# Half of the probability transposes on VectorE with quadrant moves by DMA, float32 value products on column halves, masked copies of 1024 columns

## The chip, the cores and the metric

The kernel runs on one core of one Trainium2 chip. The metric is device time in microseconds (us) of one execution, lower is better.

## The reference

The input `x` has 4096 rows of 512. Layer 0 is a masked attention of 8 heads of 64 over all 4096 nodes: `h = relu(layernorm(x))` gives the queries, keys and values are inputs of their own. Layer 1 is a mean over the first 64 neighbours of each row and two linear maps. What the change touches is layer 0:

```python
def _L0_gnn_ref(x1, x2, v, adj):
    q = x1.reshape(n, HEAD_SIZE, -1).transpose(1, 0, 2) * SCALE
    k = x2.reshape(n, HEAD_SIZE, -1).transpose(1, 0, 2)
    vv = v.reshape(n, HEAD_SIZE, -1).transpose(1, 0, 2)
    scores = jnp.einsum('hnd,hmd->hnm', q, k)
    scores = jnp.where(adj > 0, scores, NEG_FILL)
    attn = jax.nn.softmax(scores, axis=-1)
    out = jnp.einsum('hnm,hmd->hnd', attn, vv)
```

All is float32.

## The kernel before, in words

`build` has three stages. `attention_inputs` normalises `x`, turns it and stores the queries as 128 steps (`q_scr`), and prepares the keys and values of head 0. `attention` does the 8 heads. `aggregate` does layer 1, and the change leaves it alone.

The attention has 128 **steps**: one step is one head and 256 rows (two row blocks `b` of 128), 16 steps to a head. Two steps make a pair (`p`), and `a` is 0 or 1 within the pair. Every engine walks the same list of **slots**, 16 to a step (`CPS`), and does in slot `i` what several helper conditions give it; nothing but semaphores ties the engines together, and each engine keeps the written order. Work that belongs to a step comes later in the list by a lag: `T_LAG` for the transposes, `L_LAG` for the low halves, `V_LAG` for the products with the values.

One slot holds:

- TensorE, scores (L405): two matmuls of 512 columns into one bank of `ps` (two banks in turn). Products are made float32-exact from float32r operands: keys are stacked as high and low part on the 128 partitions, the queries come as a high and a low pass.
- VectorE, mask (`masked`, L722, called at L476): adds the mask of 512 columns to the scores, writes them to `pr[a][b]` and keeps the maximum. After 8 of them it reduces the maxima (L480).
- ScalarE, exponential (L531): `pr` in place, pieces of 1024 columns with their sums, 8 to a step, in odd slots.
- TensorE, transposes (L416): four 128x128 blocks of `pr` through the identity into `pt2`, 256 keys by 256 rows; 16 such groups to a step.
- ScalarE (L522) copies the group out as float32r `pt_hi`, VectorE (L499) takes the rest into `pt_lo`.
- TensorE, values (L434): for each of the two key blocks one product with `pt_hi` and one with `pt_lo`, 256 columns each, stationary operand `v_st` of 128 columns (64 high, 64 low), accumulated in `po`.

At the end of a step ScalarE copies `po` out (L537), TensorE folds high and low parts (L444), VectorE sums and inverts the denominators (L486, L488) and ScalarE scales (L545).

SyncE (SP) has the queue of DMAs `ahead` (L570): per step two masks of 1 MB (L557; in head 0 the stores of the masks instead, L157), two halves of the next queries (L562), the store of one result (L567). GpSimd (POOL) splits the queries (L623, L625), loads the adjacency in head 0 (L143), and in `split_part` (L630) reads, splits and stores the keys and values of the next head, which `next_head` (L683) loads.

Of the kernel before, what the change touches and what calls it, by code (L numbers as in the profile page):

```python
# [31 lines left out]
EV = 8  # L32
T_LAG = CPS + 3
L_LAG = T_LAG + 1
V_LAG = T_LAG + 3
# [10 lines left out]
CPL, UPL = CPB // KL, UPS // KL  # L46
KW, VW = N // KC, NB // KC
assert UPS == CPS and UPS % EV == 0 and KC == CPB == SPH // 2
# [14 lines left out]
def build(nc, x, adj, x2t, v, wnb_t, bnb, wline_t, bline, out):  # L63
# [6 lines left out]
    v_scr = nc.dram_tensor("v_scr", (H - 1, P, NB, P), FR).ap()  # L70
    with ExitStack() as kernel_ctx:
# [3 lines left out]
        with ExitStack() as ctx:  # L75
# [3 lines left out]
            with ExitStack() as phase:  # L79
                layer_1 = [(wnb_t.rearrange("(k p) c -> p k c", p=P), weights[:, 0]),  # L80
                           (wline_t.rearrange("(k p) c -> p k c", p=P), weights[:, 1]),
                           (bnb, biases[:, 0, :]), (bline, biases[:, 1, :])]
                attention(nc, phase, common, adj, x2t, v, q_scr, mask_scr, k_scr, v_scr, att_scr, layer_1)
# [8 lines left out]
def shared_tensors(nc, ctx, weights):  # L92
# [10 lines left out]
    c.v_st = sb("v_st", [P, NB, P], FR)  # L103
# [8 lines left out]
    c.s_khi, c.s_ksplit, c.s_vhi, c.s_vsplit = (sem(f"s_{n}") for n in ("khi", "ksplit", "vhi", "vsplit"))  # L112
# [10 lines left out]


def split_values(pool, c, dst, raw, n):

    pool.tensor_copy(dst[:, :, 0:DH], raw).then_inc(c.s_vhi, 1)
    pool.wait_ge(c.s_vhi, n + 1)
    pool.tensor_tensor(dst[:, :, DH:], raw, dst[:, :, 0:DH].bitcast(F32), ALU.subtract).then_inc(c.s_vsplit, 1)
# [31 lines left out]
def attention_inputs(nc, ctx, c, x, adj, x2t, v, q_scr, mask_scr):  # L161
# [20 lines left out]
    v_raw = sb("v_raw0", [P, NB, DH], F32)  # L182
# [8 lines left out]
    s_v0 = [sem(f"s_v0{g}") for g in range(LK)]  # L191
# [11 lines left out]
    with nc.Block() as block:  # L203
# [39 lines left out]
        def _(act):  # L243
# [4 lines left out]
            values = v.rearrange("(t p) c -> p t c", p=P)  # L248
            for g in range(LK):
                blocks = slice(g * NB // LK, (g + 1) * NB // LK)  # L250
                act.dma_start(v_raw[:, blocks], values[:, blocks, 0:DH]).then_inc(s_v0[g], 16)
# [22 lines left out]
        def _(pool):  # L274
# [20 lines left out]
            pool.wait_ge(c.s_ksplit, KC)  # L295
            for q in range(KC):
                if q % (KC // LK) == 0:
                    pool.wait_ge(s_v0[q * LK // KC], 16)
                blocks = slice(q * VW, (q + 1) * VW)
                split_values(pool, c, c.v_st[:, blocks], v_raw[:, blocks], q)  # L300
# [21 lines left out]
def attention(nc, ctx, c, adj, x2t, v, q_scr, mask_scr, k_scr, v_scr, att_scr, layer_1):  # L322
# [9 lines left out]
    def sem(name):  # L332
# [6 lines left out]
    v_raw = sb("v_raw", [P, VW, DH], F32)  # L339
    k_part = sb("k_part", [P, KW], FR)  # L340
    v_part = sb("v_part", [P, VW, P], FR)
    q_raw = sb("q_raw", [P, 2, ROWS], F32)
    q_st = sb("q_st", [P, 2, 2, ROWS], FR)
    pt_hi = sb("pt_hi", [P, EV, 2, ROWS], FR)
    pt_lo = sb("pt_lo", [P, EV, 2, ROWS], FR)
    o_sb = sb("o_sb", [P, 2, ROWS], F32)
    att_sb = sb("att_sb", [P, 2, RB, DH], F32)
    cmax = sb("cmax", [P, 2, RB, CPB], F32)
# [10 lines left out]
    s_qk, s_pv, s_msk, s_max, s_exp, s_t, s_hi, s_lo, s_o, s_fold, s_den, s_rden, s_att = (  # L359
        sem(f"s_{n}") for n in ("qk", "pv", "msk", "max", "exp", "t", "hi", "lo", "o", "fold", "den", "rden", "att"))  # L360
# [3 lines left out]
    s_kraw, s_vraw, s_kout, s_vout = (sem(f"s_{n}") for n in ("kraw", "vraw", "kout", "vout"))  # L364
# [8 lines left out]
    def part(p, i, lag):  # L373


        n = SLOTS * p + i - lag
        there = not isinstance(p, int) or 0 <= n < STEPS * UPS
        g = (i - lag) % SLOTS
        return n, g // UPS, g % UPS, g, there

    def slots(eng, slot):

        for i in range(SLOTS):
            slot(0, i)
        with eng.Fori(1, PAIRS) as p:
            for i in range(SLOTS):
                slot(p, i)
        for i in range(V_LAG + 4):
            slot(PAIRS, i)

    with nc.Block() as block:
        @block.tensor
        def _(pe):
            def slot(p, i, head=None):

                n, a, k, g, there = part(p, i, 0)
                if there:
# [5 lines left out]
                    ge(pe, s_msk, n - SBK + 1)  # L403
                    for half in range(2):
                        last = pe.matmul(ps[:, g % SBK, :], q_st[:, a, half, b * P:(b + 1) * P],  # L405
                                         c.k_st[:, ck * CW:(ck + 1) * CW], start=half == 0, stop=half == 1)
                    last.then_inc(s_qk, 1)
                n, a, u, g, there = part(p, i, T_LAG)
                if there:
                    if u % (UPS // PIECES) == 0:  # L410

                        pe.wait_ge(s_exp, exp_count(p, i, T_LAG, u // (UPS // PIECES)))
                    ge(pe, s_lo, n - TBK + 1)
                    for m in range(2):
                        for b in range(RB):
                            last = pe.matmul(pt[:, g % TBK, m, b * P:(b + 1) * P],  # L416
                                             pr[a][b][:, (2 * u + m) * P:(2 * u + m + 1) * P],
                                             c.ident[:, :], is_transpose=True, start=True, stop=True)
                    last.then_inc(s_t, 1)
                n, a, u, g, there = part(p, i, V_LAG)  # L420
                if there:
                    e = g % EV
                    if u == 0:

                        ge(pe, s_att, step_count(p, i, V_LAG) - 1)
                    if head is not None and i >= V_LAG and u % UPL == 0:
                        pe.wait_ge(s_v[u // UPL], 16 * head)
                    if head is not None and i == SLOTS - 1:
                        for g in range(u // UPL + 1, KL):
                            pe.wait_ge(s_v[g], 16 * head)  # L430
# [737 lines left out]
```

## Time and profile before

| | |
|---|---|
| time, median of 3 runs | 3849.21 us (3848.87 to 3849.38) |
| the profiled execution's own time | 3850.93 us |
| its span in the profile | 3849.3 us |
| mean granted TensorE clock | 0.989 of full speed (2.4 GHz) |
| first and last score product (L405) | 118.9 us and 3004.4 us |
| TensorE, VectorE, ScalarE, GpSimd busy | 96%, 89%, 70%, 15% of the span |
| DMA moved | 506.49 MB, mean 132 GB/s |
| queue of SP and ACT (q1) | 150912 packets, 388.56 MB, 29.2% of 16 engines |

Stages by time: inputs to about 115 us, attention from there to about 3030 us (head 0, in which the masks are made, ends near 455 us), layer 1 after it. A matmul's busy time is modelled and matmuls are pipelined, so the pace of TensorE is read from the distance between starts. In timeline rows the first two columns are the start and the length in us, and merged rows end in their count.

### The profile page before, as it was taken

Reading aid. Unit: us, or ns where it says so; the run is one execution under the profiler, and the core shown is the slowest. Engines: PE = TensorE matmul, PEld = TensorE weight load, DVE = VectorE, ACT = ScalarE, POOL = GpSimd, SP = SyncE. Lnnn points to the kernel's source line nnn. Section 1 sums busy time; section 2 is a strip of 40 time slices with the busy share of each in tenths; the row PEclk is TensorE's granted clock in tenths of the full one; section 3 lists DMA queues with packets and bytes.
Section 4 is the critical chain, followed back from the end, with each engine's and each line's share of the span. In section 5 each row is a group of like instructions: output and inputs, shape, how many; then the busy total and the mean of one; then the engine's idle time right before and its main releaser. Section 6 shows DMA issues by size and latency. Waiting matters only on the chain. (4 is left out here: it accounts for less than half of the span.)

```text
span 3849.3 us, 85692 instructions
## 1 busy us (share of the span) xinstructions
PE 3699.7 (96%) x24832; PEld 3162.8 (82%) x24832; DVE 3426.3 (89%) x7544; ACT 2710.8 (70%) x4916; POOL 569.2 (15%) x894
## 2 busy tenths in 40 slices
PE   2799999999999999999999999999999899799999
PEld 1588899989998999899989989999999544577777
DVE  3699999999999999999999999999999666899996
ACT  2587788888888888888888888888888522444443
POOL 2122221121122112112221121221000000000000
PEclk9899999999999999999999999999999999899999
DMA  8888753344334333433443344334222233222221
GB/s 222 224 210 203 218 156 127 116 151 135 125 129 157 133 115 134 150 127 125 136 155 120 125 143 142 120 130 153 103 106 85 60 107 101 80 98 98 98 87 60
DMA packets 192263, 506.49 MB, mean 132 GB/s; under 512 B 57312, under 2 KB 98272, under 8 KB 155104
## 3 DMA queue, kind: packets, MB, share of 16 engines
q1 hardware_dynamic: 150912, 388.56, 29.2%
q0 software_dynamic: 36864, 114.32, 12.2%
q10 hardware_dynamic: 4448, 3.15, 0.4%
q8 instruction: 19, 0.31, 0.0%
q14 instruction: 20, 0.16, 0.0%
HBM read 443.02 MB, written 96.47 MB: 140 GB/s over the span
## 5 line engine op out<-in xcount | busy, mean ns | idle before, releaser
L522 ACT ACTIVATE pt_hi<-pt 128x512 fp32r<-128x512 f32 x2048 | 1216.8, 594 | 538.1 <-PE pt L416 521.7
L722 DVE CUSTOM_DVE_ANT_0 pr<-ps,mask 128x512 f32<-128x512 f32 x2048 | 1408.5, 688 | 160.0 <-PE ps L405 72.6
L499 DVE TENSOR_TENSOR pt_lo<-pt,pt_hi 128x512 fp32r<-128x512 f32 x2048 | 1402.6, 685 | 5.4 <-ACT pt_hi L522 5.3
L405 PE MATMUL ps<-k_st,q_st 128*128 128x512 f32 x4096 | 1302.2, 399 | 17.1 <-POOL q_st L625 9.5
L416 PEld LDWEIGHTS pt<-ident,pr 128*128 128x128 f32 x8192 | 1018.8, 140 | 274.8 <-ACT pr L531 0.9
L434 PE MATMUL po<-pt_hi,v_st 128*128 128x256 f32 x4096 | 1227.7, 322 | 8.4 <-DVE pt_lo L499 8.2
L416 PE MATMUL pt<-ident,pr 128*128 128x128 f32 x8192 | 1227.3, 272 | 0.7 <-ACT pr L531 0.7
L531 ACT ACTIVATE pr<-pr,nmax 128x1024 f32<-128x1024 f32 x1024 | 1168.7, 1141 | 14.0 <-DVE nmax L480 14.0
L434 PE MATMUL po<-pt_lo,v_st 128*128 128x256 f32 x4096 | 1058.8, 281 | 0.0
L434 PEld LDWEIGHTS po<-pt_hi,v_st 128*128 128x128 f32 x4096 | 774.0, 189 | 10.2 <-DVE pt_lo L499 10.0
L434 PEld LDWEIGHTS po<-pt_lo,v_st 128*128 128x128 f32 x4096 | 782.0, 191 | 0.0
L405 PEld LDWEIGHTS ps<-k_st,q_st 128*128 128x128 f32 x4096 | 631.6, 190 | 27.6 <-DVE cmax L722 14.9
L1125 PE MATMUL p_o<-y_hi,keep_t 128*128 128x512 f32 x1024 | 412.1, 402 | 0.3 <-ACT keep_t L1089 0.3
L1125 PE MATMUL p_o<-y_lo,keep_t 128*128 128x512 f32 x1024 | 400.6, 391 | 0.0
L1089 ACT ACTIVATE keep_t<-p_k 128x1024 fp32r<-128x1024 bf16 x128 | 131.4, 1026 | 265.9 <-PE p_k L1114 265.8
L623 POOL CAST q_st<-q_raw 128x256 fp32r<-128x256 f32 x128 | 52.1, 407 | 1687.7 <-DMA q_raw<-q_scr 1285.3
L1046 DVE TENSOR_TENSOR_SCAN seen<-edge 128x4096 bf16<-128x4096 bf16 x32 | 278.1, 8692 | 20.2 <-ACT edge L761 9.2
L948 PE MATMUL pl<-weights,ht 128*128 128x512 f32 x512 | 228.6, 600 | 0.0
L1125 PEld LDWEIGHTS p_o<-y_hi,keep_t 128*128 128x128 f32 x1024 | 192.9, 188 | 38.5 <-ACT keep_t L1089 0.5
L1125 PEld LDWEIGHTS p_o<-y_lo,keep_t 128*128 128x128 f32 x1024 | 192.9, 188 | 37.6
L531 ACT ACTIVATION_READ_ACCUMULATOR pr<-pr,nmax 128x1 f32 x1024 | 195.2, 191 | 0.0
L948 PEld LDWEIGHTS pl<-weights,ht 128*128 128x128 f32 x512 | 95.4, 191 | 110.1 <-issue 108.5
(83 smaller groups left out, 1972.0 us busy)
## 6 DMA issues: line engine op xcount, KB each, us to landing
mask<-mask_scr SPq DMA_DIRECT2D x225, 1024.0 KB, 5.0
weights<-in_adj POOLq DMA_DIRECT2D x32, 1024.0 KB, 9.6
mask_scr<-mask SPq DMA_DIRECT2D x64, 512.0 KB, 5.0
weights<-mask_scr SPq DMA_DIRECT2D x31, 1024.0 KB, 5.4
q_raw<-q_scr SPq DMA_DIRECT2D x256, 64.0 KB, 4.5
k_raw<-in_x2t POOLq DMA_DIRECT2D x112, 128.0 KB, 3.1
k_scr<-k_part POOLq DMA_DIRECT2D x56, 256.0 KB, 2.8
v_scr<-v_part POOLq DMA_DIRECT2D x56, 256.0 KB, 2.3
```

The lines of the kernel that those rows point to most:

```text
L405: last = pe.matmul(ps[:, g % SBK, :], q_st[:, a, half, b * P:(b + 1) * P], c.k_st[:, ck * CW:(ck + 1) * CW], start=half == 0, stop=half == 1)
L416: last = pe.matmul(pt[:, g % TBK, m, b * P:(b + 1) * P], pr[a][b][:, (2 * u + m) * P:(2 * u + m + 1) * P], c.ident[:, :], is_transpose=Tru ...
L434: last = pe.matmul(po[:, a, 0:ROWS], c.v_st[:, 2 * u + m, :], src[:, e, m, :], start=(u == 0 and m == 0 and s == 0), stop=(u == UPS - 1 an ...
L499: dve.tensor_tensor(pt_lo[:, e], pt[:, g % TBK], pt_hi[:, e].bitcast(F32), ALU.subtract)\
L522: act.activation(pt_hi[:, e], pt[:, g % TBK], ACT.Copy).then_inc(s_hi, 1)
L531: act.activation(pr[a][b][:, cols], pr[a][b][:, cols], ACT.Exp, bias=nmax[:, a, b:b + 1], accum_out=rsum[:, a, b, piece:piece + 1]).then_i ...
L623: pool.tensor_copy(q_st[:, a, 0, :], q_raw[:, a, :]).then_inc(s_qhi, 1)
L722: return dve.tensor_tensor_reduce(out=out, in0=scores, in1=mask, scale=1.0, scalar=LOWEST, op0=ALU.add, op1=ALU.max, accum_out=top)
L948: last = pe.matmul(dst[:, b, :], ht[:, b, k, :], weights[:, n, k, :], start=k == 0, stop=k == KB - 1)
L1046: dve.tensor_tensor_scan(seen[:, :], edge[b][:, :], edge[b][:, :], 0.0, ALU.add, ALU.max)\
L1089: act.activation(keep_t[:, g % 2], p_k[:, g % 2], ACT.Copy).then_inc(s_kt, 1)
L1125: last = pe.matmul(p_o[:, i, :], keep_t[:, g % 2, m, :], y[:, G * g + m, :], start=(g == 0 and m == 0 and s == 0), stop=(g == NG - 1 and m ...
```

## The change

**Keys 0 to 2047 of each row ("x half")** are no longer turned by TensorE. VectorE transposes `pr` in place in 32x32 blocks, 1024 columns at a time (4 instructions to a step). Then SP issues 32 DMAs per step, each moving a block of 32 partitions by 512 float32 (64 KB) from one partition quadrant of `pr` to another of the new tile `ptx`. **Keys 2048 to 4095 ("t half")** go through TensorE and ScalarE as before, 8 groups to a step, but the copy stays float32 (`pt_sb`), and there is no low part: L499 is gone.

**The value products** are float32 matmuls with 64 stationary columns. The x half accumulates into partitions 0 to 63 of `po`, the t half into 64 to 127, in turn, in four bursts of 8 products to a step (32 products of 256 columns instead of 64). The fold gives 64 columns instead of 128.

**The mask** is applied to 1024 columns at once: `ps` has two buffers of two banks, 8 instructions to a step instead of 16. The score products are the same.

**The values** are no longer split: POOL's split, its reads and its stores of the values are gone; the host lays `v` out in the order of the bursts, and `v_st` (64 columns per key block) is loaded straight from the input.

Lags in slots: exponentials from 9, VectorE's transposes at 11, 13, 19 and 21, TensorE's at 24, 26, ... 38, bursts at 29, 33, 37 and 41, fold at 44.

```diff
-EV = 8
-T_LAG = CPS + 3
-L_LAG = T_LAG + 1
-V_LAG = T_LAG + 3
+QUADS = P // 32
+XPIECES = PIECES // 2
+QW = XPIECES * PW // QUADS
+TG = 2
+TGS = N // 2 // P // TG
+TRING = 4
+BURSTS = 4
+BK = N // 2 // P // BURSTS
+QPP = QUADS // XPIECES
+X_DONE = 16 * QPP * QUADS
+X_LAG = CPB + 1
+T_LAG = 3 * CPB
+V_LAG = T_LAG + 5
+DEN_LAG = T_LAG + 2
+O_LAG = V_LAG + 4 * BURSTS - 2
+FOLD_LAG = O_LAG + 1
+ATT_LAG = O_LAG + 3
...
-    SBK, TBK = 2, 4
-    ps = psum("ps", [P, SBK, CW])
-    pt = psum("pt2", [P, TBK, 2, ROWS])
+    ps = psum("ps", [P, 2, PW])
+    pt = psum("pt2", [P, 2, TG, ROWS])
...
+                for w in range(BURSTS):
+                    q, a, there = step_at(p, i, V_LAG + 4 * w)
...
+                    if w == 0:
+                        ge(pe, s_att, 2 * p + q - 1)
+                        for b in range(RB):
+                            for piece in range(XPIECES):
+                                pe.wait_ge(s_xld[a][b][piece], X_DONE * p + X_DONE * ((q - a) // 2 + 1))
...
+                    pe.wait_ge(s_pt, 2 * TGS * p + TGS * q + 2 * w + 2)
+                    for m in range(BK):
+                        x = BK * w + m
+                        pe.matmul(po[0:DH, a, 0:ROWS], c.v_st[:, 2 * BK * w + m, :],
+                                  ptx[:, a, :, 32 * x:32 * x + 32], start=x == 0, stop=x == BURSTS * BK - 1)
+                        last = pe.matmul(po[DH:P, a, 0:ROWS], c.v_st[:, 2 * BK * w + BK + m, :],
+                                         pt_sb[:, (2 * w + m // TG) % TRING, m % TG, :],
+                                         start=x == 0, stop=x == BURSTS * BK - 1)
                     last.then_inc(s_pv, 1)
...
+                for b in range(RB):
+                    for piece in range(XPIECES):
+                        q, a, there = step_at(p, i, X_LAG + CPB * b + 2 * piece + 2)
+                        if there:
+                            cols = slice(piece * PW, (piece + 1) * PW)
+                            dve.wait_ge(s_expx, 8 * p + 4 * q + 2 * b + piece + 1)
+                            dve.transpose(pr[a][b][:, cols], pr[a][b][:, cols]).then_inc(s_xt, 1)
...
-                    dve.tensor_tensor(pt_lo[:, e], pt[:, g % TBK], pt_hi[:, e].bitcast(F32), ALU.subtract)\
-                        .then_inc(s_lo, 1)
...
+            def move_quadrants(p, a, b, piece):
+
+                sp.wait_ge(s_xt, 8 * p + 4 * a + 2 * b + piece + 1)
+                passed(sp, s_sp_passed)
+                if b == 0 and piece == 0:
+                    ge(sp, s_pv, 8 * p + 4 * a - 4)
+                for quad in range(piece * QPP, (piece + 1) * QPP):
+                    for r in range(QUADS):
+                        sp.dma_start(ptx[32 * quad:32 * quad + 32, a, QUADS * b + r, :],
+                                     pr[a][b][32 * r:32 * r + 32, quad * QW:(quad + 1) * QW])\
+                            .then_inc(s_xld[a][b][piece], 16)
```

In SP's order for a step, each row block has its mask DMA first, then (second block) the store of a result, then its 16 moves; the two query loads close the step. The first burst of a step waits for all 32 moves of the step.

## Rows read from the trace of the kernel before

**Rows 1.** The page, part 1: busy us, share of the span, instructions.

```profile
PE 3699.7 (96%) x24832; PEld 3162.8 (82%) x24832; DVE 3426.3 (89%) x7544; ACT 2710.8 (70%) x4916; POOL 569.2 (15%) x894
```

**Rows 2.** Timeline of TensorE over one slot of head 3.

```profile
1504.54 0.63 PE L405 MATMUL ps<-k_st,q_st 128*128 128x512 f32 x2
1505.01 0.60 PE L416 MATMUL pt<-ident,pr 128*128 128x128 f32 x4
1505.36 0.36 PE L434 MATMUL po<-pt_hi,v_st 128*128 128x256 f32 x1
1505.56 0.28 PE L434 MATMUL po<-pt_lo,v_st 128*128 128x256 f32 x1
1505.68 0.28 PE L434 MATMUL po<-pt_hi,v_st 128*128 128x256 f32 x1
1505.80 0.28 PE L434 MATMUL po<-pt_lo,v_st 128*128 128x256 f32 x1
1505.92 0.62 PE L405 MATMUL ps<-k_st,q_st 128*128 128x512 f32 x2
```

**Rows 3.** Waits, 1200 to 2200 us: us in total, times, longest us.

```profile
DVE pr L722 <- PE ps L405: 24.1, 47, 1.1
...
PEld ps L405 <- DVE cmax L722: 2.3, 3, 0.9
```

**Rows 4.** Timeline of SP's queue, two steps of head 3.

```profile
1521.88 0.33 SPq L557 DMA_DIRECT2D mask<-mask_scr  x1
1522.41 1.14 SPq L562 DMA_DIRECT2D q_raw<-q_scr  x2
1523.74 0.43 SPq L567 DMA_DIRECT2D att_scr<-att_sb  x1
...
1544.92 1.14 SPq L562 DMA_DIRECT2D q_raw<-q_scr  x2
```

**Rows 5.** The same view at the start of the attention.

```profile
114.72 2.48 SPq L562 DMA_DIRECT2D q_raw<-q_scr  x4
```

**Rows 6.** Timeline of TensorE's weight loads in layer 1, float32 products of 512 columns.

```profile
3129.78 0.19 PEld L948 LDWEIGHTS pl<-weights,ht 128*128 128x128 f32 x1 [0.24 <-issue]
...
3130.21 0.19 PEld L948 LDWEIGHTS pl<-weights,ht 128*128 128x128 f32 x1 [0.24 <-issue]
3130.64 0.19 PEld L948 LDWEIGHTS pl<-weights,ht 128*128 128x128 f32 x1 [0.24 <-issue]
```

**Rows 7.** The line L948 by itself: durations in ns, min/median/max.

```profile
L948 PE MATMUL pl<-weights,ht x512: 592/592/1061, 3044.7 to 3286.7; 128*128 128x512 f32 x171
```

**Rows 8.** Groups by line and shape, 1200 to 2200 us (busy us, mean ns | idle before).

```profile
L722 DVE CUSTOM_DVE_ANT_0 pr<-ps,mask 128x512 f32<-128x512 f32 x711 | 489.9, 689 | 57.8 <-PE ps L405 24.1
L499 DVE TENSOR_TENSOR pt_lo<-pt,pt_hi 128x512 fp32r<-128x512 f32 x712 | 487.9, 685 | 0.0
...
L522 ACT ACTIVATE pt_hi<-pt 128x512 fp32r<-128x512 f32 x712 | 423.1, 594 | 182.0 <-PE pt L416 176.2
L531 ACT ACTIVATE pr<-pr,nmax 128x1024 f32<-128x1024 f32 x356 | 406.3, 1141 | 0.0
```

**Rows 9.** The widest plain VectorE pass, in layer 1, from the same view of the whole span.

```profile
L1050 DVE SCALAR_TENSOR_TENSOR keep<-seen,edge 128x4096 bf16<-128x4096 bf16 x32 | 141.6, 4425 | 3.8
```

**Rows 10.** The query load L562 by itself, with its time from issue to landing.

```profile
L562 SPq DMA_DIRECT2D q_raw<-q_scr x256: 472/539/1596, 114.7 to 2962.4; - x128
L562 SPq MOVE q_raw<-q_scr x244: 29/29/29, 183.1 to 2962.3; - x122
...
DMA to landing us min/median/max: 2.1/4.5/10.8
```

**Rows 11.** Windows in head 0 and later: busy us by engine, clock, DMA share, GB/s.

```profile
200.00:300.00 100.00, 99.70 (x716) 89.05 (x715) 97.50 (x246) 80.53 (x154) 24.02 (x36) 1.00 0.84 213
...
500.00:1000.00 500.00, 499.57 (x3649) 451.45 (x3649) 468.94 (x1157) 409.37 (x780) 97.85 (x155) 1.00 0.41 136
```

**Rows 12.** DMA issues by kind: count, KB each, median us to landing.

```profile
mask<-mask_scr SPq DMA_DIRECT2D x225, 1024.0 KB, 5.0
```

More of the change, by code:

```diff
@@ L190, in attention_inputs @@
     s_k0 = [sem(f"s_k0{g}") for g in range(LK)]
[L191 removed]
+    s_v0 = sem("s_v0")
     masks = c.masks
@@ L247, in _ @@
                     act.dma_start(k_raw[half * DH:(half + 1) * DH, cols], x2t[0:DH, cols]).then_inc(s_k0[g], 16)
[L248 to L251, printed above, removed]
+            act.dma_start(c.v_st[:, :, :], v[0]).then_inc(s_v0, 16)
             act.wait_ge(s_var, 1)
@@ L294, in _ @@
                 masks.load(pool, adj, t, t)
[L295 to L300, printed above, removed]
+            pool.wait_ge(s_v0, 16)
             for t in range(2, PRE_MASKS + 2):
@@ L371, in attention, with score @@
     SLOTS = 2 * CPS
[L373 to L379, printed above, removed]
+    def score(p, i):
+        g = i % SLOTS
+        return SLOTS * p + i, g // CPS, g % CPS, not isinstance(p, int) or p < PAIRS
     def slots(eng, slot):
-        for i in range(SLOTS):
-            slot(0, i)
-        with eng.Fori(1, PAIRS) as p:
+        for p in range(2):
             for i in range(SLOTS):
                 slot(p, i)
-        for i in range(V_LAG + 4):
+        with eng.Fori(2, PAIRS) as p:
+            for i in range(SLOTS):
+                slot(p, i)
+        for i in range(TAIL):
             slot(PAIRS, i)
@@ L394, in slot @@
             def slot(p, i, head=None):
-                n, a, k, g, there = part(p, i, 0)
+                n, a, k, there = score(p, i)
                 if there:
@@ L406, in slot @@
                                          c.k_st[:, ck * CW:(ck + 1) * CW], start=half == 0, stop=half == 1)
                     last.then_inc(s_qk, 1)
-                n, a, u, g, there = part(p, i, T_LAG)
+                q, a, there = step_at(p, i, FOLD_LAG)
                 if there:
[L410 to L414, printed above, removed]
+                    pe.wait_ge(s_o, 2 * p + q + 1)
+                    for b in range(RB):
+                        last = pe.matmul(po[:, a, b * P:b * P + DH], o_sb[:, a, b * P:(b + 1) * P],
+                                         c.fold[:, 0:DH], start=True, stop=True)
+                    last.then_inc(s_fold, 1)
@@ L418, in slot @@
                                              c.ident[:, :], is_transpose=True, start=True, stop=True)
                     last.then_inc(s_t, 1)
[L420 to L430, printed above, removed]
-                    pe.wait_ge(s_lo, n + 1)
-                    for m in range(2):
-                        for s, src in enumerate((pt_hi, pt_lo)):
-                            last = pe.matmul(po[:, a, 0:ROWS], c.v_st[:, 2 * u + m, :], src[:, e, m, :],
-                                             start=(u == 0 and m == 0 and s == 0),
-                                             stop=(u == UPS - 1 and m == 1 and s == 1))
-                    last.then_inc(s_pv, 1)
@@ L438, in slot @@
-                if i % CPS == 8:
-                    s, a, there = finished(p, i, 2)
-                    if there:
-                        pe.wait_ge(s_o, s + 1)
-                        for b in range(RB):
-                            last = pe.matmul(po[:, a, b * P:(b + 1) * P], o_sb[:, a, b * P:(b + 1) * P],
-                                             c.fold[:, :], start=True, stop=True)
-                        last.then_inc(s_fold, 1)
-            for i in range(SLOTS):
-                slot(0, i)
@@ L450, in _ @@
+            for p in range(2):
+                for i in range(SLOTS):
+                    slot(p, i)
+            with pe.Fori(2, SPH // 2) as p:
                 for i in range(SLOTS):
@@ L510, in _ @@
                     slot(p, i)
-            for i in range(V_LAG + 4):
+            for i in range(TAIL):
                 slot(PAIRS, i)
```

238 lines of the change are left out of this document (121 added, 117 removed).

## The prediction

> **What bounds it now.** I read the page's busy shares first, then one slot of the timeline, then the waits. The shares [rows 1] put TensorE at 96% and VectorE at 89%, too close to say which one paces. The timeline of TensorE does say it [rows 2]: one slot runs from 1504.54 to 1505.92, 1.38 us, and nothing in it is free. Two score products take 0.47 (0.23 each for 512 columns), the step from four transposes to the value products is 0.35, the value products come at 0.12 after a first one at 0.20. Spread over its parts that is 0.46 for scores, 0.44 for four transposes (the first value product waits for the array behind them), 0.48 for four value products. The waits agree [rows 3]: in 1000 us, some 700 slots, VectorE waits 24.1 us for scores and TensorE 2.3 us for VectorE. So TensorE sets the pace and VectorE is a few per cent behind. The period of a step, from query load to query load, is 1544.92 - 1522.41 = 22.5 us [rows 4], I use 22.45: 16 x 1.38 = 22.1 and the fold. 128 steps of it are 2874 us of the 3849.
>
> **TensorE, part by part.** Scores don't change: 16 x 0.46 = 7.4 us a step. Transposes halve: 8 groups x 0.44 = 3.5 us (7.0 before). Value products become float32. Layer 1 has such products: 32 tiles x 2 maps x 4 = 256 of them show as 512 instructions [rows 7], so a float32 product is two instructions, and their loads are 0.43 us apart for 512 columns [rows 6]. For 256 columns I take half, 0.215 an instruction, 0.43 a product. 32 products are 13.8 us one after the other, and 6.9 us if the two column halves run side by side; before it was 16 x 0.48 = 7.7. No matmul of the trace uses half of the columns, so these are the two bounds. I take 6.9: the two streams share neither stationary columns nor output partitions, and the written order (x, t, x, t) lets the second instruction of one run beside the first of the other. The Trainium skill (TensorEngine Tiling (Array Packing), Key Properties) says that different tiles can execute loads and matmuls in parallel; no row here shows it. By that rule the price is the 6.9, without it the 13.8.
>
> Each burst goes from full width to halves and back, 8 changes a step. If a change waits for the array to empty, it costs the 0.28 that a product lasts less the 0.12 at which the next one starts [rows 2], 0.16; between 0 and 1.3 us a step, I take 0.8. The same page says that a change of tiling mode drains TensorE; by it the sum would have 1.3 here. The fold keeps its four instructions, about 0.45. Sum for TensorE: 7.4 + 3.5 + 6.9 + 0.8 + 0.45 = **19.1 us**, with some friction 19.3.
>
> **VectorE.** Low parts (16 x 0.685) go. A plain pass costs 685 ns for 512 and 4425 for 4096 [rows 8, 9], that is 1.04 ns an element and 0.15 fixed, so 1.22 us for 1024. Eight masks 9.8 us. The block transpose isn't in the trace; at the pace of a plain pass it takes 1.22, four are 4.9 us; at half that rate they are 9.2. Sum 14.7 (19.0 at half rate) and small reductions: VectorE is not the bound either way.
>
> **ScalarE.** Busy 409 of 500 us now [rows 11], 18.4 a step. Eight copies go, 8 x 0.594 [rows 8]: 13.6. Off the path. POOL loses its value split; nobody waited on it, and I count nothing.
>
> **SP and the moves.** This is where I expect the gain to go. A step adds 32 DMA issues to SP, which has few now. The trace has no DMA between 32-partition blocks. Bounds for one issue: 0.33 us for a lone mask load, 0.62 for each of four query loads in a row at the start (2.48 / 4) [rows 4, 5]. The nearest row is the query load in the loop, same 64 KB, part of the partitions (64), two in a row: 1.14 for two, 0.57 each, of which a register MOVE of 0.03 goes [rows 4, 10], since the moves have fixed addresses. I take **0.54**. What SP does already costs per step 0.53 (mask) + 1.33 (queries) + 0.48 (store) [rows 4] (start to start, the last with its gap) and a second mask, 2.9; with four new waits 3.3. SP then works 32 x 0.54 + 3.3 = 20.6 us a step.
>
> The waits make a loop that is longer than either engine. The first burst of a step (slot 29) waits for all moves, and TensorE keeps its order, so scores and transposes of later slots queue behind it; VectorE and ScalarE starve behind those. From the last move: landing 2.1 us (the least of a 64 KB load [rows 10], whose median is 4.5), then TensorE from slot 29 to 35: two bursts 2 x 1.72, six score slots 2.76, three transpose groups 1.3, changes 0.4, 7.9 in all; mask and transpose on VectorE 2.4; then the 16 moves of the second row block, 16 x 0.54 = 8.6. Together 21.0. Meanwhile SP has the queries, a mask, the first block's 16 moves, a mask and a store, 11.5, which fits in the 12.4 before. I take **21.3 us** a step against 22.45.
>
> **DMA volume.** The moves are 2.1 MB a step, 93 GB/s more. Heads 1 to 7 have a DMA share of 0.41 at 136 GB/s [rows 11]; at that rate it becomes 0.7, no bound. Head 0 has 0.84 at 213 GB/s already: it becomes 1.12 to 1.21, less a little for the value traffic that goes. So its 16 steps are paced by DMA at about 25 us, +2.5 each, +40 us in all; the ends are 0 (as now) and +70.
>
> **Start and end.** Before the first step nothing on the path changes. After the last score there remain now 24 us of transposes and products; after the change exponentials, 16 moves (8.6), landing and four bursts (6.9) make the same. Nothing counted; bound 10 us either way.
>
> **Sum.** Heads 1 to 7: 112 x (21.3 - 22.45) = -129. Head 0: +40. From the profiled execution's 3850.9 that gives 3762; the median lies 1.7 lower, so **3760 us**.
>
> **Rivals.**
>
> (B) Issues are cheap. At 0.375 or less (a lone mask load and a gap) the loop is 12.4 + 6 = 18.4, and TensorE's 19.3 paces: 112 x 3.15 = 353 less, +40: about 3540, and 3480 if head 0 gains too. For it: the shortest issue in the rows. Against: the issues on fewer than 128 partitions are the dear ones. 0.22.
>
> (C) Column halves run one after the other; the change doesn't do what its form says. TensorE: 7.4 + 3.5 + 13.8 + 0.45 = 25.2, with friction 25.8, and everything else is hidden below it. 128 x 3.35 = +430: about **4280**, slower. It decides from the point where a product costs more than 0.32 us instead of 0.215 (TensorE's other 12.2 us, and 22.45). For it: nothing in the trace shows an overlap. Against: no shared resource that I can name. 0.15.
>
> (D) Issues are dearer than 0.6, since both ends lie in SBUF on a quarter of the partitions. Then SP's own work paces: 32 x 0.62 + 3.3 = 23.1, which gives 112 x 0.65 + 40, about 3965; at 0.7 it is 25.7 and 4255. Break-even of the whole is near 0.58. For it: rows 5. 0.20.
>
> (E) The moves take the DMA engines at half rate. Then 0.28 more share becomes 0.56, heads 1 to 7 are near 0.97 and head 0 near 1.5: 16 x 11 us more, 112 x -0.5, about 3970. For it: a mask load of 1 MB on all partitions lands in 5.0 us [rows 12], and nothing shows what 32 partitions do. 0.07. The Trainium skill (SBUF — State Buffer, Door 1: The DMA port swizzle) states that 32 partitions reach half of the ports, 189 against 328 GB/s; by that page a step's moves take 11.1 us of DMA at least, an estimate from its figure, and the time would be this rival's.
>
> My own case (A) has 0.36: the nearest row supports its price, and it lies between B and D, which differ from it only in that price. Its own range is 3650 to 3890 (issue 0.45 to 0.58).
>
> **Chances and range.** A measurement here can tell 0.2% (8 us) from no change. Faster: B, and nearly all of A, 0.56. Slower: C, D, E and the end of A, 0.40. Same 0.04. The range goes from B with a gain in head 0 (3480) to D near 0.68 (4190); outside lie C, the end of D and a little below B, 0.2. Since the signs split, A's own range above stands beside it.
>
> **What would show it.** Right: in heads 1 to 7 a step of 21 to 21.5 us; SP's queue with runs of 8 and 16 issues 0.54 apart and little idle; TensorE's wait at the first burst, for DMA `ptx<-pr`, of 1 to 3 us a step; VectorE near 75% and ScalarE near 64%; float32 products whose starts lie 0.43 apart for four instructions; head 0 with a DMA share near 1. Wrong: no wait at the first burst (B); starts 0.86 apart for four instructions (C); SP without idle time and issues of 0.6 or more (D); moves that land 5 us or more after issue (E); block transposes of 2.3 us.

## The result, and the profile after

The change makes the kernel slower: **4263.94 us** median of 4 runs (4260.13 to 4275.47) against 3849.30 beside it (3848.87 to 3850.57), ratio 1.108 with a 95% interval of 1.106 to 1.110. The forecast was 3760 with a range to 4190, so sign and range both missed. The profiled execution took 4265.82 us.

The page, part 1 and the clock, answers to [rows 1]:

```profile
PE 3584.5 (84%) x20736; PEld 2399.7 (56%) x20736; DVE 2648.8 (62%) x3960; ACT 2166.7 (51%) x3892; POOL 414.0 (10%) x654
...
PEclk8789889998999899999999999999999989899999
```

Every compute engine has become less busy. None of them is near its limit any more, so the queues come next. The timeline of SP's queue in head 3 answers to [rows 4]:

```profile
1509.21 11.22 SPq L582 DMA_DIRECT2D ptx<-pr  x16
1520.63 1.17 SPq L566 DMA_DIRECT2D q_raw<-q_scr  x2
1522.68 0.34 SPq L561 DMA_DIRECT2D mask<-mask_scr  x1
1523.31 10.12 SPq L582 DMA_DIRECT2D ptx<-pr  x16
1533.78 0.34 SPq L561 DMA_DIRECT2D mask<-mask_scr  x1
1534.38 0.37 SPq L571 DMA_DIRECT2D att_scr<-att_sb  x1
1534.95 10.11 SPq L582 DMA_DIRECT2D ptx<-pr  x16
1545.33 1.17 SPq L566 DMA_DIRECT2D q_raw<-q_scr  x2
```

Read it from query load to query load: 1545.33 - 1520.63 = 24.70 us, and no stretch of it is free. The two runs of 16 moves take 1533.78 - 1523.31 = 10.47 and 1545.33 - 1534.95 = 10.38, together 20.85. The rest of SP's work is 3.85. SP waits only 28.1 us in 1000:

```profile
SPq L75 <- DVE pr L492: 28.1, 18, 6.8
```

The line of the moves by itself (the durations are ns, min/median/max; the waits are us and times) and TensorE's waits, 1500 to 2500 us, which answer to [rows 3]:

```profile
L582 SPq DMA_DIRECT2D ptx<-pr x4096: 507/590/2093, 131.2 to 3423.4; - x196
...
DMA to landing us min/median/max: 1.9/2.9/13.5
```

```profile
PEld po L442 <- issue: 176.9, 337, 4.5
...
PE po L442 <- DMA ptx<-pr: 82.1, 37, 4.0
PEld po L409 <- ACT o_sb L543: 64.0, 40, 1.6
```

The issue's own time is 0.590. From start to start it is more: 10.12 us is 15 distances and one last issue, so (10.12 - 0.59) / 15 = 0.635. "issue" means that the profile shows nothing that the engine waited for. TensorE waits for the moves, 82.1 us in the window's 40 steps. It also waits at the fold (L409), 1.6 us in every step, which the forecast had not seen.

TensorE's timeline in one burst of products:

```profile
1501.07 0.70 PE L401 MATMUL ps<-k_st,q_st 128*128 128x512 f32 x2
1501.70 0.43 PE L442 MATMUL po<-ptx,v_st 128*64 128x256 f32 x1
1501.71 0.43 PE L444 MATMUL po<-pt_sb,v_st 128*64 128x256 f32 x1
1501.97 0.38 PE L442 MATMUL po<-ptx,v_st 128*64 128x256 f32 x1
1501.97 0.38 PE L444 MATMUL po<-pt_sb,v_st 128*64 128x256 f32 x1
...
1503.27 0.38 PE L442 MATMUL po<-ptx,v_st 128*64 128x256 f32 x1
1503.27 0.38 PE L444 MATMUL po<-pt_sb,v_st 128*64 128x256 f32 x1
1503.58 0.73 PE L401 MATMUL ps<-k_st,q_st 128*128 128x512 f32 x2
```

The products of the two column halves start in the same 0.01 us, and pair follows pair at (1503.27 - 1501.97) / 6 = 0.217. Four instructions in 0.43 us: the halves run side by side. Before the first pair 0.63 - 0.46 (two scores) = 0.17 is lost, before the second 0.05, and before the next score 0.31 - 0.22 = 0.09: together 0.31 us a burst for the two changes from full width to halves and back, 1.24 us a step.

VectorE's prices, from the groups of the page, which answer to [rows 8]:

```profile
L728 DVE CUSTOM_DVE_ANT_0 pr<-ps,mask 128x1024 f32<-128x1024 f32 x1024 | 1248.4, 1219 | 1259.8 <-PE ps L401 1137.1
...
L492 DVE STREAM_TRANSPOSE pr<-pr 128x1024 f32<-128x1024 f32 x512 | 635.0, 1240 | 2.1 <-ACT pr L525 2.1
```

And what a long wait does to the clock. TensorE's timeline at one of the waits, then windows around it (the last three numbers are granted clock, DMA share and GB/s):

```profile
1522.06 0.68 PE L442 MATMUL po<-ptx,v_st 128*64 128x256 f32 x1 [4.03 <-DMA ptx<-pr]
...
1522.96 0.63 PE L442 MATMUL po<-ptx,v_st 128*64 128x256 f32 x1
...
1523.39 0.63 PE L442 MATMUL po<-ptx,v_st 128*64 128x256 f32 x1
```

```profile
250.00:450.00 200.00, 152.57 (x906) 99.59 (x907) 119.34 (x194) 96.43 (x182) 26.13 (x43) 0.87 0.91 226
1000.00:1400.00 400.00, 343.70 (x2107) 227.97 (x2107) 238.97 (x384) 226.41 (x432) 50.36 (x80) 0.92 0.71 191
...
1522.00:1524.00 2.00, 1.94 (x10) 1.20 (x12) 0.00 (x0) 0.00 (x0) 0.39 (x1) 0.50 0.42 96
1524.00:1526.00 2.00, 2.00 (x12) 0.97 (x9) 0.00 (x0) 0.00 (x0) 0.72 (x1) 0.70 0.87 328
```

After 4.03 us without work the pairs come 0.43 apart instead of 0.217, at the lower level of the clock (0.50, 1.2 GHz). Its seven distances take 1.5 us longer. In this kernel little of that reaches the step, because SP, which sets it, waits for the other engines only 28.1 us in 1000: the lower clock follows from the wait. The first two windows answer to [rows 11]: head 0 has a DMA share of 0.91, and heads 1 to 7 have 0.71.

**Where the 415 us are.** VectorE inverts the denominators once in each step (L488 before, L499 after), which gives the same mark in both traces. To the first mark: 150.3 us before, 146.0 after (-4.3). The 16 steps behind it, head 0 and its end: 375.1 and 484.8 (+109.7). The other 111: 2492.2 and 2785.2 (+293.0), 25.1 us a step instead of 22.45. From the last mark to the end: 831.7 and 848.2 (+16.5). Sum +414.9, the difference of the spans.

The 25.1 has two parts. Six steps, one near each change of head from 1 to 7, take 32.4 to 33.1 us (22.6 to 23.5 before). The other 104 steps take 24.71 on average, which is the 24.70 read from SP's queue. So SP's queue accounts for some 250 of the 293 us, and the changes of head for nearly all of the rest; what lengthens those six steps was not worked out.

### The profile page after: what moved, and what is told of

Its sections match the earlier page's. It is cut to its first block and busy times, and to the rows that moved or that the text cites. A ratio compares the mean times of both kernels' runs of the same rounds, so it can differ in the third digit from the quotient of the medians.

```text
span 4264.2 us, 70424 instructions
## 1 busy us (share of the span) xinstructions
PE 3584.5 (84%) x20736; PEld 2399.7 (56%) x20736; DVE 2648.8 (62%) x3960; ACT 2166.7 (51%) x3892; POOL 414.0 (10%) x654
## 5 line engine op out<-in xcount | busy, mean ns | idle before, releaser
L728 DVE CUSTOM_DVE_ANT_0 pr<-ps,mask 128x1024 f32<-128x1024 f32 x1024 | 1248.4, 1219 | 1259.8 <-PE ps L401 1137.1
L442 PE MATMUL po<-ptx,v_st 128*64 128x256 f32 x4096 | 1156.0, 432 | 359.3 <-DMA ptx<-pr 337.6
L534 ACT ACTIVATE pt_sb<-pt 128x512 f32<-128x512 f32 x1024 | 609.2, 595 | 1481.6 <-PE pt L422 1481.6
L444 PE MATMUL po<-pt_sb,v_st 128*64 128x256 f32 x4096 | 1158.0, 433 | 0.0
L442 PEld LDWEIGHTS po<-ptx,v_st 128*64 128x64 f32 x4096 | 585.6, 154 | 833.1 <-issue 649.5
L492 DVE STREAM_TRANSPOSE pr<-pr 128x1024 f32<-128x1024 f32 x512 | 635.0, 1240 | 2.1 <-ACT pr L525 2.1
L422 PE MATMUL pt<-ident,pr 128*128 128x128 f32 x4096 | 631.9, 278 | 0.2 <-ACT pr L525 0.2
L422 PEld LDWEIGHTS pt<-ident,pr 128*128 128x128 f32 x4096 | 520.3, 145 | 132.7 <-issue 10.2
L444 PEld LDWEIGHTS po<-pt_sb,v_st 128*64 128x64 f32 x4096 | 586.1, 154 | 0.0
L1043 DVE TENSOR_TENSOR_SCAN seen<-edge 128x4096 bf16<-128x4096 bf16 x32 | 278.1, 8692 | 19.6 <-ACT edge L758 11.7
L1122 PEld LDWEIGHTS p_o<-y_lo,keep_t 128*128 128x128 f32 x1024 | 193.7, 189 | 37.5
L409 PE MATMUL po<-fold,o_sb 128*128 128x64 f32 x512 | 84.4, 287 | 148.2 <-ACT o_sb L543 148.2
```

The source lines that it names most:

```text
L422: last = pe.matmul(pt[:, g % 2, m, b * P:(b + 1) * P], pr[a][b][:, key:key + P], c.ident[:, :], is_transpose=True, start=True, stop=True)
L442: pe.matmul(po[0:DH, a, 0:ROWS], c.v_st[:, 2 * BK * w + m, :], ptx[:, a, :, 32 * x:32 * x + 32], start=x == 0, stop=x == BURSTS * BK - 1)
L444: last = pe.matmul(po[DH:P, a, 0:ROWS], c.v_st[:, 2 * BK * w + BK + m, :], pt_sb[:, (2 * w + m // TG) % TRING, m % TG, :], start=x == 0, s ...
L492: dve.transpose(pr[a][b][:, cols], pr[a][b][:, cols]).then_inc(s_xt, 1)
L534: act.activation(pt_sb[:, g % TRING], pt[:, g % 2], ACT.Copy).then_inc(s_pt, 1)
L728: return dve.tensor_tensor_reduce(out=out, in0=scores, in1=mask, scale=1.0, scalar=LOWEST, op0=ALU.add, op1=ALU.max, accum_out=top)
```

## The experiments

The theory after the result was that SP's rate of issue sets the step (theory 1), with TensorE's own sum hidden below it. The rivals were the bytes of the moves and a TensorE that is slower than forecast. no_moves, no_moves_serial, quarter_bytes and half_issues ran once each, beside the kernel before at 3849.77 us; wide_moves, act_share and the two with a late fold ran once each beside 3850.4.

The steps in the table are the distances of the marks named above: the sum of the 16 of head 0, and the median and mean of 110 distances of the later heads.

| kernel | us | 16 steps, head 0 | median step | mean step |
|---|---|---|---|---|
| before | 3849 | 375.1 | 22.45 | 22.49 |
| after | 4264 | 484.8 | 24.58 | 25.15 |
| no_moves | 3690.1 | 370.5 | 21.03 | 21.03 |
| no_moves_serial | 4134.0 | 410.4 | 24.70 | 24.70 |
| quarter_bytes | 4195.7 | 451.5 | 24.26 | 24.86 |
| half_issues | 3814.7 | 443.4 | 21.03 | 21.50 |
| wide_moves | 3744.6 | 399.7 | 21.03 | 21.27 |
| act_share | 3846.9 | 450.4 | 21.05 | 21.69 |
| no_moves_late_fold | 3532.0 | 365.1 | 19.61 | 19.71 |
| act_share_late_fold | 3836.4 | 455.7 | 20.84 | 21.55 |
| share_late_v6 | 3841.7 | 458.9 | 20.83 | 21.54 |
| share_poolq_late_v6 | 3820.0 | 438.1 | 20.83 | 21.57 |
| share_poolq_late_v5 | 3818.9 | 445.1 | 20.85 | 21.47 |
| half_share_poolq_late | 3760.3 | 442.8 | 19.64 | 21.12 |

### no_moves: the moves taken away

```diff
...
 def move_quadrants(p, a, b, piece):
+    if not isinstance(p, int) or p > 0:
+        return
...
```

The moves of the first pair of steps stay, and TensorE and VectorE wait for those alone. The products then read old data.

> The changed kernel with the quadrant moves made in the first pair of steps only; afterwards the products read what then stands in ptx, so the output is not the reference's. Theory 1 (SP's queue of 32 issues per step sets the pace): without it TensorE sets it, by the sum of the prediction at 19.1 to 19.6 us a step instead of 24.7, and the time is 3480 to 3560 us. Rival (the float32 products, the switches between full and half width or the clock cost more than was summed): a step of 21 us or more and 3750 us or more.

Measured 3690.12 us, a step of 21.03. All of the loss is in the moves. But the step is not the 19.3 us of the forecast's TensorE sum: it is the 21 us of the expectation's rival, and the time lies between the two ranges. The waits of 1500 to 2500 us name the rest:

```profile
PEld po L409 <- ACT o_sb L544: 76.8, 48, 1.6
PEld po L442 <- issue: 68.9, 190, 0.4
```

The fold waits 1.6 us in each of 48 steps. Before each of 190 bursts the weight loads stand idle for 0.36 us; the starts show 0.31 us a burst lost to the changes of width.

### no_moves_serial: one column half after the other

As no_moves, with the 8 products of a burst written as four with `ptx`, then four with `pt_sb`.

```diff
...
                     for m in range(BK):
                         x = BK * w + m
                         pe.matmul(po[0:DH, a, 0:ROWS], c.v_st[:, 2 * BK * w + m, :],
                                   ptx[:, a, :, 32 * x:32 * x + 32], start=x == 0, stop=x == BURSTS * BK - 1)
+                    for m in range(BK):
+                        x = BK * w + m
                         last = pe.matmul(po[DH:P, a, 0:ROWS], c.v_st[:, 2 * BK * w + BK + m, :],
...
```

> As no_moves, but each burst makes its four products on the low column half first and then the four on the high half, instead of in turn. If the halves overlap because neighbouring products lie on different halves, a burst grows from 1.8 to about 3.5 us and a step by 4 x 1.7 = 6.9 us: 26.3 us a step, 4380 us. If the overlap does not depend on the order (TensorE reaches ahead over four products), or if there is none in truth, the time is that of no_moves within 1%.

Measured 4133.95 us: +3.67 us a step. The alternation is worth that much, and it works in the kernel after. The expectation was +6.9 for a pair that runs one after the other, or less than 1% if the order didn't matter; neither came. The trace has the reason: even in this order the second half begins before the first has ended (the first starts at 1502.45 and its eighth and last instruction at 1504.02, the second half starts at 1503.37). It comes 0.92 us late in each of four bursts, and that is the 3.67.

### quarter_bytes and half_issues: bytes against issues

quarter_bytes moves 128 of the 512 columns with the same number of DMAs (so the products read old data for the rest). half_issues moves 1024 columns at once with half of the DMAs, to places other than those that the products want.

```diff
...
-                        sp.dma_start(ptx[32 * quad:32 * quad + 32, a, QUADS * b + r, :],
-                                     pr[a][b][32 * r:32 * r + 32, quad * QW:(quad + 1) * QW])\
+                        cut = QW if isinstance(p, int) and p == 0 else QW // 4
+                        sp.dma_start(ptx[32 * quad:32 * quad + 32, a, QUADS * b + r, 0:cut],
+                                     pr[a][b][32 * r:32 * r + 32, quad * QW:quad * QW + cut])\
...
```

> All 32 moves of a step stay, each moves 128 columns instead of 512 after the first pair (the rest of ptx keeps old values, the output is not the reference's). Theory 1 (issues): a step stays at 24.7 us in heads 1 to 7, the time stays above 4180 us, at most head 0 gains. Rival (the transfers, by bytes or ports): a step loses up to the 5 us by which it stands above TensorE's sum, and the time comes under 3900 us.

```diff
-X_DONE = 16 * QPP * QUADS
+X_DONE = 16 * QPP * QUADS // 2
...
-                    for r in range(QUADS):
-                        sp.dma_start(ptx[32 * quad:32 * quad + 32, a, QUADS * b + r, :],
-                                     pr[a][b][32 * r:32 * r + 32, quad * QW:(quad + 1) * QW])\
+                    for r in range(0, QUADS, 2):
+                        sp.dma_start(ptx[32 * quad:32 * quad + 32, a, QUADS * b + r:QUADS * b + r + 2, :]
+                                     .rearrange("p r c -> p (r c)"),
+                                     pr[a][b][32 * r:32 * r + 32, piece * PW:(piece + 1) * PW])\
...
```

> 16 moves of 32 partitions by 1024 columns instead of 32 of 512: the same bytes from and to the same quadrants, half of the issues (the columns land in the wrong places, the output is not the reference's). Theory 1: SP needs 24.7 - 16 x 0.63 = 14.6 us, TensorE paces again at 19.5 to 20.5 us a step, 3500 to 3700 us. Rival (bytes or ports): 4150 us or more, no issue gap closes.

Two kernels that part the theories: 4195.7 us with a quarter of the bytes, 3814.7 with half of the issues. SP's timelines, quarter_bytes first:

```profile
1523.47 10.12 SPq L583 DMA_DIRECT2D ptx<-pr  x16
```

```profile
1510.19 5.03 SPq L582 DMA_DIRECT2D ptx<-pr  x8
```

16 issues take the same 10.12 us with a quarter of the bytes, and 8 take 5.03 with twice the bytes in each. The price is per issue. With 16 issues the median step falls to 21.03, exactly that without moves: in heads 1 to 7 theory 1 holds. The whole missed the 3500 to 3700 us expected of half_issues, by the fold's wait in the step (21.03 instead of 19.5 to 20.5) and by head 0, below.

### wide_moves: 8 issues on all partitions

```diff
-X_DONE = 16 * QPP * QUADS
+X_DONE = 16 * QPP
...
-                for quad in range(piece * QPP, (piece + 1) * QPP):
-                    for r in range(QUADS):
-                        sp.dma_start(ptx[32 * quad:32 * quad + 32, a, QUADS * b + r, :],
-                                     pr[a][b][32 * r:32 * r + 32, quad * QW:(quad + 1) * QW])\
-                            .then_inc(s_xld[a][b][piece], 16)
+                for r in range(piece * QPP, (piece + 1) * QPP):
+                    sp.dma_start(ptx[:, a, QUADS * b + r, :], pr[a][b][:, r * QW:(r + 1) * QW])\
+                        .then_inc(s_xld[a][b][piece], 16)
```

> The 32 moves of a step become 8, each on 128 partitions with 512 columns: the same bytes, a quarter of the issues (the data then lie elsewhere than the products want them, so the output is not the reference's). Theory 1 (SP's issues set the step in heads 1 to 7, and the volume of the moves sets only head 0): the step of heads 1 to 7 stays at the 21.0 us of the kernels without moves or with 16, and the stretch to the 18th query load, which grew from 488 to 610 us, stays above 550 us as with 16 moves; whole 3760 to 3830 us. Rival (transfers on 32 partitions are slow because they use few ports, in head 0 too): the first stretch falls towards 490 us and the whole to about 3700 us.

Measured 3744.6 us, between theory 1's 3760 to 3830 and the rival's 3700. Heads 1 to 7 are as theory 1 says. In head 0 the result lies between the two as well: to the 18th query load it ran 526 us, where theory 1 had above 550 and the rival 490. Its 16 steps take 29 us more than without moves; in half_issues they take 73 more. The windows of 1000 to 1400 us, no_moves first, then wide_moves and half_issues, show why (the last two numbers are DMA share and GB/s):

```profile
1000.00:1400.00 400.00, 377.86 (x2512) 255.23 (x2511) 283.95 (x458) 269.09 (x515) 58.45 (x93) 1.00 0.38 129
```

```profile
1000.00:1400.00 400.00, 376.32 (x2480) 253.65 (x2480) 279.92 (x450) 265.67 (x508) 56.15 (x89) 0.99 0.65 225
```

```profile
1000.00:1400.00 400.00, 371.30 (x2458) 249.98 (x2458) 277.72 (x449) 263.23 (x505) 57.19 (x91) 1.00 0.82 224
```

At the same bytes and nearly the same step, the moves on 128 partitions take 0.27 of the DMA engines' time, those on 32 take 0.44. That is 96 / 0.27 = 356 GB/s at full share against 95 / 0.44 = 216. In the kernel after, whose step is longer, they take 0.71 x 25.15 - 0.38 x 21.03 = 9.9 us of DMA time a step (the windows' shares, the mean steps) for 2.1 MB, 212 GB/s. The Trainium skill (SBUF — State Buffer, Door 1: The DMA port swizzle) has 189 GB/s for 32 partitions and 328 for all, measured on transfers of 1 MiB. The traces agree on the order and nearly on the ratio, and stand above both figures: by 12 to 14% for 32 partitions, by 9% for all.

**Head 0 has two limits.** With a quarter of the bytes its 16 steps still take 451.5 us; there SP waits only 5.5 of 200 us. With half of the issues they take 443.4; there SP waits 65 of 200 us, and the DMA share is 0.96. Take either away and the other keeps most of the 114 us that head 0 has over no_moves: 81 and 73. wide_moves takes both down and keeps 29. In head 0 VectorE also waits for the adjacency that it turns into masks: 7.1 us of the same 200 in the kernel before, 21.3 in no_moves, 37.5 in the kernel after. It waits 48.9 in wide_moves, the fastest head 0 of those with moves, so that wait by itself doesn't set the time; how much goes through it was not tried.

### no_moves_late_fold: TensorE's own sum

no_moves, with the fold two slots later:

```diff
...
-FOLD_LAG = O_LAG + 1
-ATT_LAG = O_LAG + 3
+FOLD_LAG = O_LAG + 3
+ATT_LAG = O_LAG + 5
...
```

> The kernel without moves after the first pair, with the fold 3 slots after the output copy instead of 1, and the division 2 slots later too. My forecast's TensorE sum was 19.3 us for a step, and 21.04 us were measured without moves. Theory: 1.6 us of the gap is the fold that waits for ScalarE's o_sb copy, queued behind an exponential; it goes, and the step is 19.3 to 19.6 us, the whole 3480 to 3530 us. Rival: TensorE works at its own sum (mode changes, spacing) and the wait only moves on to the next burst: the step stays above 20.6 us, the whole above 3640 us.

Measured 3531.96 us, a step of 19.61. The fold's wait is gone, and with it 1.4 us of the step. TensorE's sum is found within 0.1: 7.4 + 3.5 + 6.9 + 1.24 + 0.45 = 19.49.

### act_share and act_share_late_fold: a version that computes everything

ScalarE issues the moves with `r == 3`, after the same wait for VectorE's transpose.

```diff
...
+ACT_R = (3,)
...
                     for r in range(QUADS):
+                        if r in ACT_R:
+                            continue
                         sp.dma_start(ptx[32 * quad:32 * quad + 32, a, QUADS * b + r, :],
...
```

> A version that computes all of it: ScalarE issues the 8 of a step's 32 moves that go to every fourth place, SP the other 24. Theory 1 (SP's issue rate): SP's work of a step is 24 x 0.633 + 4.4 = 19.6 us, below TensorE's 21.0, so the step of heads 1 to 7 falls from 24.7 to 21.0 to 21.6 us and the whole to 3780 to 3900 us (head 0 stays slow). Rival (what limits is the queue that takes the moves, or their landing behind one another, whoever issues them): the step stays at 24.7 us and the whole at about 4260 us. If ScalarE's issues cost its exponentials dear, the step is between, with TensorE waiting for pt_sb.

> Both edits that leave the computation whole: 8 of 32 moves issued by ScalarE, and the fold 3 slots after the output copy. SP's sum is 19.6 us, TensorE's 19.4: theory 1 gives 19.6 to 20.3 us for a step and 3600 to 3720 us in all. If the fold's wait was covered by others in this kernel, the time is that of act_share.

Measured 3846.94 and 3836.42 us. The same 32 moves of the same size, 8 of them issued elsewhere, give 417 us back. So what cost them in heads 1 to 7 lies on SP's side and not in the work of the DMA engines. SP's issuing and SP's queue move together in this edit; that it is the issuing is read from the timeline, where the issues stand back to back at one price whatever they move. act_share is as theory 1 said; act_share_late_fold missed its 3600 to 3720 and came within 11 us of act_share. The Trainium skill (DMA: Bandwidth & Descriptors, Issuing engines are not separate DMA queues) says that issuing from several engines saves only the time that initiation takes on the sequencer, which is usually small beside the DMA. The runs agree that this time is what is saved; in this kernel, with 32 issues of 0.65 us in a step of 24.7, it isn't small. The late fold gave 0.2 us a step of the 1.6 that I had expected: in this kernel the moves came too late by then (TensorE waited for them 54.2 us in 44 steps), and in act_share the wait at the fold had covered for it.

### Later bursts, queries on POOL, and half of the moves on ScalarE

share_late_v6 is act_share_late_fold with each burst one slot later (`V_LAG = T_LAG + 6`). share_poolq_late_v6 also gives the two query loads to POOL. share_poolq_late_v5 has `V_LAG` back at 5. These three and the last one ran 4 to 10 times each.

> The version with 8 of 32 moves issued by ScalarE and the fold 3 slots late ran a step of 20.85 us: not SP's sum of 19.6, since TensorE waited 1.14 us a step for the last moves to land (54.2 us in 44 waits of 1000 us). Here every product burst comes one slot later (V_LAG from 5 to 6 slots behind the transposes), one slot being about 1.3 us. If that wait is all that is left over TensorE's sum, the step is 19.7 to 20.1 us and the whole 3700 to 3770 us; if SP or the transfers pace it (SP waits only 2 us a step by then), the step stays above 20.5 us and the whole above 3800 us.

> As share_late_v6, with the two loads of the queries (1.17 to 1.3 us of SP in each step) issued by POOL instead. SP's sum falls from 19.6 to 18.3 us. If SP still sets the step of heads 1 to 7, it loses up to 1.2 us of it against share_late_v6 (up to 130 us in all); if TensorE's 19.6 us or head 0's transfers bound it, the time is within 30 us of share_late_v6.

> share_poolq_late_v6 (3820 us) with V_LAG back at 5 slots behind the transposes. A slot later took nothing off for share_late_v6 against its twin, where SP's rate held the step at 20.8 us. If with SP's 18.3 us the last moves land in time anyway, the time is within 10 us of 3820 us; if their landing still ends TensorE's wait, it is 15 to 60 us above.

Measured 3841.72 (ratio to the kernel before 0.998, interval 0.997 to 0.999), 3820.02 (0.992, 0.990 to 0.993) and 3818.88 us (0.991, 0.989 to 0.992). The later bursts brought nothing, against the 70 us or more that I had expected: the wait for the moves went, and waits of TensorE for VectorE's masks, which free `ps`, grew (from 26.5 to 76.1 us, 139 times). share_poolq_late_v6 came within the 30 us expected unless SP's sum sets the step. share_poolq_late_v5 came within its 10 us, although TensorE waits 71.8 us in 1000 for the moves there, where its expectation had 15 to 60 us more. The two query loads brought 22 us, nearly all of it in head 0 (458.9 to 438.1 us), and nothing in the median step, although SP now waits 139.8 of 1000 us for VectorE's transposes. So with 24 issues the step of 20.8 is not SP's sum. Since a later burst doesn't shorten it either, it isn't the landing of the moves alone; which chain closes it was not shown, only that it goes away with 16 issues on SP, below.

half_share_poolq_late is share_poolq_late_v5 with 16 of the 32 moves on ScalarE:

```diff
-ACT_R = (3,)
+ACT_R = (2, 3)
```

> The same with half of the moves (16 of 32) issued by ScalarE: SP's sum falls to some 12.5 us a step and ScalarE's rises by another 8 x 0.63 = 5 us on its queue to about 23 us if issues cost it as they cost SP (13.1 us of activations and 10 of issues). Theory (an issue costs the engine that makes it its 0.63 us, whoever it is): ScalarE becomes the bound, the step rises to 22.5 to 24 us and the whole to 4000 to 4200 us. Rival (ScalarE issues beside its activations, as in the trace of the shared version, where a move starts before the exponential ahead of it has ended): the step stays at 20.5 to 21 us or falls, the whole 3750 to 3840 us.

Measured **3760.27 us** (3751.01 to 3774.66), ratio 0.975, interval 0.973 to 0.978: faster than both kernels. My theory in this expectation fell, and its rival's range holds. Its timeline of ScalarE:

```profile
1502.90 0.60 ACT L535 ACTIVATE pt_sb<-pt 128x512 f32<-128x512 f32 x1
1503.38 1.16 ACT L526 ACTIVATE pr<-pr,nmax 128x1024 f32<-128x1024 f32 x1
1503.70 1.23 ACTq L550 DMA_DIRECT2D ptx<-pr  x2
1504.42 0.21 ACT L526 ACTIVATION_READ_ACCUMULATOR pr<-pr,nmax 128x1 f32 x1
1504.96 1.26 ACTq L550 DMA_DIRECT2D ptx<-pr  x2
1506.39 0.60 ACT L535 ACTIVATE pt_sb<-pt 128x512 f32<-128x512 f32 x1 [1.76 <-PE pt L423]
```

The issues run beside the exponential that was started before them, from 1503.70 in an exponential that lasts to 1504.54. The four issues end at 1506.22, and the next activation starts at 1506.39: what is longer than the exponential may hold it back, and ScalarE had idle time for that. Most steps now take 19.6 us, TensorE's sum. The mean is 21.12: in heads 1 to 6 nearly every second step is longer, mostly by 1 to 6 us, and more at a change of head. In head 7, when no further head is prepared, all steps but the first take 19.6, and the DMA share is 0.77 (2700 to 2900 us) where it was 0.84 in head 6 (2400 to 2600 us). So the longer steps go with the preparation of the next head; which of its transfers or waits makes them was not worked out.

## Why the prediction was wrong

**The price of an issue failed.** The step "I take 0.54" is the one. It measured 0.635 from start to start, 0.65 with the gaps between the pieces: 20.85 us a step instead of 17.3. SP's other work was 3.85 instead of 3.3. Together 24.7 instead of 20.6, and the queue itself, not the loop of 21.3 that the forecast worked out, was the longest thing. That no_moves and half_issues both fall to 21.03 and quarter_bytes stays at 24.26 shows it. Of the 504 us between forecast and result, 422 are in heads 1 to 7 (+293 measured, -129 forecast), 70 in head 0 and 12 at the ends. [Rows 5] had the answer, 0.62 for each of four issues in a row; I took the row that looked nearer, two issues in 1.14, halved it and took a register move off. But two issues hold one distance and one last issue, four hold three and one: (2.48 - 1.14) / 2 = 0.67 is the distance that [rows 4, 5] had together, and a run of 16 is made of distances. The break-even was 0.58, so 0.54 and 0.62 lay on both sides of it.

One of the signs given for being right came all the same: TensorE waits 82.1 / 40 = 2.05 us a step for `ptx<-pr`, within the 1 to 3. That wait also stands below a saturated queue, so it doesn't tell the forecast from rival D. The forecast's own range was also set too high for its formula: by the loop, issues of 0.45 to 0.58 give some 3600 to 3840 us, not 3650 to 3890. And C, D and E alone have 0.42, more than the 0.40 given for slower.

**Rival D is what happened.** Its sum with both terms as measured gives the step: 32 x 0.65 + 3.85 = 24.65. With the price alone put right it gives about 4075 us. The other 190 or so are SP's other work (62), the changes of head (49), head 0 (70) and the ends (12). D's reason, that both ends lie in SBUF on a quarter of the partitions, was not tested: the query loads, from DRAM to 64 partitions, already had 0.67. Rival C's time (4280) lies nearest to the result, but its mechanism is refuted: the halves run side by side. A time that fits says nothing of the cause; the distances of the starts do.

**TensorE's sum was low.** 19.1 to 19.3 forecast, 21.03 measured without moves: 1.6 of wait at the fold for ScalarE's copy of `po`, and 1.24 instead of 0.8 for the changes of width. The products were right: 6.9 forecast, 32 x 0.217 = 6.94 measured. The Trainium skill (TensorEngine Tiling (Array Packing), Key Properties) states that tiles run in parallel and that a change of mode drains the array. The trace agrees with both: pairs 0.217 apart, and 0.31 us lost in each burst, so that my upper bound of 1.3 was nearly the value. Had issues been cheap, rival B's 19.3 would have been the 21.0 of no_moves.

**VectorE's prices** were right: 1219 ns for the mask and 1240 for the block transpose, 1220 forecast for both. ScalarE's sum was off the path as forecast; the place of one copy in its queue was not.

**Head 0** was mis-sized: +40 forecast, +110 measured, with SP and the DMA engines both as its limit. I had counted the moves at the rate of the other traffic, 0.28 x 22.45 = 6.3 us of DMA time a step, and had set out from 22.5 us a step where head 0 had 375.1 / 16 = 23.4. Rival E's half rate makes 12.6. The 9.9 us measured lie between, and heads 1 to 7 had room for them: there E's mechanism did not act.

**The ends**: 12 us together, 10 was the bound.

## What to carry to other kernels

Count the DMAs that a change adds to each queue, and price them by the longest run of issues that the trace has, start to start, not by lone ones. If the sum comes within a tenth of the step, spread the issues over engines from the start: an engine that waits anyway can issue beside its own work. Before trusting the sum of an in-order engine, look for what each of its waits queues behind on the other engine; a fixed lag of one slot cost 1.4 us of 21 here, and it showed only when the larger limit was gone.

## What the runs showed of the hardware

An issue of 32 partitions on SP took 0.63 us from start to start whether it moved 16, 64 or 128 KB (16 in 10.12 us, 16 in 10.12 us, 8 in 5.03 us). One of 128 partitions by 512 float32 within SBUF took 3.38 / 4 = 0.85 us at least, while a mask load of 128 partitions from DRAM takes 0.34. So four times the partitions cost only a third more in an issue, and the mask load, the largest of these transfers (1 MB), has the cheapest one.

Float32 products on the two column halves overlap to the full when they alternate, and still by about half when four of one half are written ahead of four of the other (3.67 us a step are lost of the 6.9 that alternating saves).
